# Scores of two units side by side, and an expert output summed per token, in a three-stage transformer pipeline

## The chip, the cores and the metric

The kernel runs on one core of one Trainium2 chip. The metric is the device time of one execution in microseconds. Five engines work in parallel, each on its own instruction list: TensorE (PE) multiplies matrices, VectorE (DVE), ScalarE (ACT) and GpSimd (POOL) work elementwise, and SyncE (SP) issues DMAs. They meet only at semaphores.

## The reference

Sixteen sequences of 512 tokens with 128 channels pass four layers, each added to its input after a layer norm: attention A, expert layer F1, attention B, expert layer F2. F1 and F2 have the same weights.

```python
x = x + _L0_attn_a_ref(_layernorm(x, axis=-1), ...)   # A: 16 heads of 64, a window of 128, bias from R @ b_nd
x = x + _L0_ffn_ref(_layernorm(x, axis=-1), ...)      # F1
x = x + _L0_attn_b_ref(_layernorm(x, axis=-1), ...)   # B: per token, attention among its 16 heads of 8
x = x + _L0_ffn_ref(_layernorm(x, axis=-1), ...)      # F2

# _L0_ffn_ref; rw are the routing weights of each token for 16 experts
q = jnp.einsum('btc,ech,bte->bth', hidden_states, q_proj, rw)   # k and v likewise
scores = jnp.einsum('bqh,bkh->bqk', q, k) * scale               # causal softmax over 512 tokens
ao = jnp.einsum('bqk,bkh->bqh', attn, v)
out = jnp.einsum('bth,ehc,bte->btc', ao, o_proj, rw)            # the expert output
```

The einsums of the expert layer weigh every expert's product by `rw`. It makes no difference whether `ao` is multiplied by the weight ahead of the matmul, or the product behind it.

## The kernel before, in words

**Tiles.** One batch (one sequence) is worked on at a time by each stage: 512 tokens are 4 tiles (NT) of 128. Matmuls that need precision in f16 are done as three: each operand is split into a high part (scaled by SPLIT = 16) and a low part, and high*high, high*low and low*high are summed (`three`, L1254). Results are scaled back by UNSPLIT = 1/256.

**Stages and the pipeline.** Q (norm and bias of A), A, R (routing of F1), F1, B and F2 work at the same time on different batches: LAG says by how many batches each runs behind. `batches` writes three filling bodies, a loop over thirteen bodies with all six stages, and four bodies of a tail in which A is absent. B keeps its data in A's tensors QT, KT and V, so A's first projection waits for B's last add (`br`).

**The order of the work.** `in_order` is a small planner. Every step is listed with its parts in `parts` (engine and microseconds), its predecessors in `needs`, and its banks in `banks_of`; the planner simulates the four engines and picks, among the parts that could start, the one with the longest way left plus the weights in PREFER (PREFER_LATER in the tail). What comes out is one fixed list for each engine. Each engine takes its list in order, and a part that waits holds up all behind it. PSUM has eight banks: S0, S1, TP and OV for Q, A and B; X0 to X3 for R, F1 and F2.

**A's units.** A has 32 units of two heads for one tile of 128 tokens (U = 32, HP = 8 per tile). `heads(u)` gives both heads of a unit in the same half of the 128 partitions; the next unit has the other half. A unit of the first tile sees 128 keys ("early"), the other 24 see 256 ("late"). Its steps: `s` (L1316: PE scores into S0 or S1; L1119: DVE adds the bias, finds the maximum, writes L; L873: ACT exponentials), `t` (L1324: PE transposes; L808: ACT copies to PT), `o` (L1335: PE times V into OV), and once for four units an AO multiply on DVE (L1129). L has three buffers (LOGITS = 3). An f32 matmul shows as two records in the trace, so a unit's scores are four.

**The expert phases.** In F, phase "qkv" makes for each expert e: `bc` (L1370: PE broadcasts the routing weight of e over 128 partitions, by `select`; L1162: DVE multiplies it into the transposed activations; L808: ACT makes the f16 high part; L775: POOL makes the low part), then `mm` (three matmuls each for q, k and v, summed over all 16 experts in X0, X1 and X2). `sc`, `tp` and `av` are the attention. Phase "o" repeats the pattern with the attention output aoT: 16 `bc` and 16 `mm` of one triple each into X1; here every odd expert's low part is made on DVE (L1168). The sum is channel-major, so it is copied (oT), transposed back by four matmuls (`ot`, L1415), and added to the residual res_x or res_y (L1185). After F2, ACT issues the output DMA (L913).

**B.** Its attention is elementwise: products of 1024 columns on POOL (L789, L652) and DVE (L652), sums on DVE (L991). The norm of Q (L998) is on DVE.

Of the kernel before, what the change touches and what calls it, by code (L numbers as in the profile page):

```python
# [39 lines left out]
LOGITS = 3  # L40
# [42 lines left out]

AHEAD = 4
# [32 lines left out]
def banks_of(s):  # L117
# [19 lines left out]
    if k == "bc":  # L137
        return ["X0" if s[2] == "o" and s[3] % 2 else "X3"]
    return {"tr": ["X2"], "gl": ["X1"], "gt": ["X2"], "qkve": ["X0", "X1", "X2"], "vt": ["X3"],
            "av": ["X0"], "oe": ["X1"], "ot": ["X2"]}.get(k, [])  # L140
# [10 lines left out]
def lo_on_dve(phase, e):  # L151
    return phase == "o" and e % 2 == 1

def parts(s):

    stage, k = s[:2]
    if k == "ln":
        return [("dve", 1.3), ("pool", 1.3), ("dve", .8)]  # L160
    if k == "sq":
        return [("dve", .9), ("pool", 1.3)]
    if k == "tr":
        return [("pe", .43), ("act", .5)] + [("dve", .65)] * (stage == "Q")
    if k in ("gt", "bo", "vt", "t", "pt"):
        return [("pe", .43), ("act", .5)]
    if k == "ot":
        return [("pe", .43), ("dve", .65)] + [("act", .1)] * (stage == "F2")
    if k == "r":
        return [("pe", .64), ("act", 1.2), ("dve", .7)]  # L170
    if k in ("qk", "v"):
        return [("pe", .64), ("act", .55)]
    if k == "g":
        return [("pe", .22), ("act", .5)]
    if k == "s":
        return [("pe", .85), ("dve", .75), ("act", .65)]
    if k == "o":
        return [("pe", .43)] + [("dve", .8)] * (s[2] % 4 == 3)
    if k == "pp":
        return [("pe", 1.9), ("dve", .25)]  # L180
    if k == "gl":
        return [("pe", .25), ("dve", .35)] + [("dve", 1.4)] * 4
    if k == "ge":
        return [("act", .2), ("dve", 1.1), ("dve", 1.0)]
    if k == "bc":
        return [("pe", .22), ("dve", .62), ("act", .54), ("dve", .62) if lo_on_dve(*s[2:]) else ("pool", 1.13)]
    if k == "mm":
        return [("pe", .64)] * (3 if s[2] == "qkv" else 1)
    if k == "qkve":
        return [("act", 1.5)]  # L190
    if k == "sc":
        return [("pe", .22 * (s[2] + 1)), ("dve", .2 + .13 * s[2]), ("act", .2 + .11 * s[2])]
    if k == "tp":
        return [("dve", .1), ("act", .3 + .11 * s[2]), ("pe", .11 * (s[2] + 1)), ("act", .2 + .11 * s[2])]
    if k == "av":
        return [("pe", 2.1), ("act", .5)]
    if k == "oe":
        return [("act", .5)]
    if k == "lat":
        return [("pe", .85), ("act", .6)]  # L200
    if k == "bp":
        return [("pe", 1.3), ("act", .4), ("pool", 2.2)]
    if k == "bq":
        return [("pool", 2.0) if s[3] else ("dve", 1.2), ("dve", 1.2)]
    if k == "bx":
        return [("dve", .4), ("dve", .35), ("act", .35), ("dve", .6)]
    if k == "bv":
        return [("pool", 2.0), ("dve", 1.2)] + [("dve", .25)] * s[3]
    assert k == "br"
    return [("pe", 1.3), ("dve", .65)]  # L210
# [6 lines left out]
def needs(s):  # L217
# [7 lines left out]
    elif k == "g":  # L225
        half = s[2] * 4 + s[3]
        return [(("Q", "r", s[3]), 0)] + [(g_step(*divmod(half - 1, 4)), 4.5)] * (s[3] % 2 == 0 and half > 0)
    elif k == "s":
        t, p = divmod(s[2], HP)
        n = [(("A", "v", 3, 1), 0), (g_step(t, p // 4 * 2 + 1), 10)]  # L230
        n += [(("A", "t", s[2] - LOGITS), 0)] * (s[2] >= LOGITS)
# [12 lines left out]
    elif k == "bc":  # L244
        n = [(stage, "gt") if s[2] == "qkv" else (stage, "av")] if maker(stage, s[2], 0) == stage or s[2] == "o" else []
# [4 lines left out]
    elif k == "oe":  # L250
        n = [(stage, "mm", "o", NE - 1)]
# [16 lines left out]
    elif s == ("F2", "ln"):  # L268
        n = [("F1", "ot"), ("B", "br")]
# [5 lines left out]
def frees(s):  # L275

    return 1 if s[1] in ("s", "bc", "sc", "gl", "bp") else len(parts(s)) - 1


def takes(s):  # L280

    if s[1] == "mm" and s[3] == 0:
        return ["X0", "X1", "X2"] if s[2] == "qkv" else ["X1"]
    if s[1] == "o" and s[2] % 4 == 0:
        return ["OV"]
    return [] if s[1] in ("o", "qkve", "oe") else banks_of(s)


def lane(s, n):
# [3 lines left out]
    if engine == "pe":  # L293
        return engine, stage in "QAB", "b" if k in ("bo", "br") else k if k in ("s", "o", "t", "pp", "pt", "bc", "mm", "sc", "tp") else ""
    if engine == "dve" and stage not in "AB":
        return engine, stage in "QAB", "lo" if k == "bc" and n == 3 else ""
# [4 lines left out]
PREFER = {("pe", "g"): 15, ("act", "F2"): 10, ("pe", "B"): 30, ("dve", "tp"): 10, ("act", "Q"): 33, ("pe",  # L301
# [1186 lines left out]
```

## Time and profile before

| | |
|---|---|
| median of 3 runs | 4741.72 us (4737.52 to 4747.27) |
| the profiled execution | 4754.81 us |
| its span | 4753.0 us |
| PE / DVE / ACT / POOL busy | 88% / 55% / 49% / 37% of the span |
| mean granted clock of PE | 0.892 of full speed |

The page tells how the whole span is shared; because the program is a pipeline of equal bodies, one body of the loop, cut into stretches, says more. A busy PE is a modelled figure: matmuls overlap, and their recorded lengths contain the overlap, so the distance between starts or the share in the chain of waits is the better price of one.

### The profile page before, as it was taken

The numbers are of one execution on the slowest core, as the hardware profiler recorded it, in microseconds if no ns is written. First come the engines' busy times: TensorE is split into PE (matmuls) and PEld (weight loads), VectorE is DVE, ScalarE is ACT, GpSimd is POOL, SyncE is SP. The second block draws the span as 40 slices with busy tenths as digits, with TensorE's granted clock in tenths as the row PEclk, the third lists the DMA queues.
The fourth block names the chain that finished last, engine by engine and source line by source line (L and its number), as shares of the span: only waits on it lengthen the run. The fifth ranks groups of instructions, "written<-read, shape, count | busy, mean of one in ns | idle before, by whom it ended". The sixth has DMA issues, their size and how long they took to land.

```text
span 4753.0 us, 69977 instructions
## 1 busy us (share of the span) xinstructions
PE 4174.4 (88%) x20450; PEld 2478.1 (52%) x20450; DVE 2608.9 (55%) x6911; ACT 2319.8 (49%) x5485; POOL 1741.2 (37%) x1444
## 2 busy tenths in 40 slices
PE   3889989899898989989898998989899898987677
PEld 1765646456473645647464564746556464553333
DVE  2222574645657464565646456564655657464665
ACT  3455545364554536456453645645364553633233
POOL 1001252523416252351525235162532516253663
PEclk9778989899898989989898998989899898987788
DMA  5231202021120202112020211201011120100000
GB/s 167 72 98 52 69 32 75 7 71 42 41 72 27 71 15 67 46 41 72 27 70 17 67 46 41 70 30 63 23 58 55 40 69 30 56 28 1 3 1 5
DMA packets 183845, 229.92 MB, mean 48 GB/s; under 512 B 14739, under 2 KB 163598, under 8 KB 166030
## 3 DMA queue, kind: packets, MB, share of 16 engines
q1 hardware_dynamic: 174990, 220.77, 14.0%
q10 hardware_dynamic: 8448, 4.20, 0.3%
q8 instruction: 198, 3.24, 0.3%
q14 instruction: 209, 1.71, 0.1%
HBM read 145.25 MB, written 79.69 MB: 47 GB/s over the span
## 4 chain that ended last, share of the span: by engine, by line
PE 64%; DVE 12%; issue 6%; POOL 5%; ACT 4%; POOLq 0%; DMA 0%; DVEq 0%; ACTq 0%; SPq 0%
PE bank_X L1254 21%; PE bank_S L1316 8%; PE bank_OV L1335 7%; PE bank_X L1370 4%; PE bank_TP L1324 4%; PE bank_S L1254 3%; PE bank_TP L1352 3%; DVE KT L991 2%; DVE a_xn L998 2%; POOL FPT L775 2%; PE bank_X L1409 1%; DVE xs L1162 1%; PE bank_S L1294 1%; POOL V L652 1%; PE bank_S L1427 1%
## 5 line engine op out<-in xcount | busy, mean ns | idle before, releaser
L775 POOL TENSOR_TENSOR FPT<-xs,FPT 128x512 f16<-128x512 f32 x768 | 923.1, 1205 | 2094.3 <-ACT FPT L808 2093.9
L1254 PE MATMUL bank_X<-FPT,wf 128*128 128x512 f16 x6144 | 1587.0, 397 | 58.5 <-POOL FPT L775 45.7
L808 ACT ACTIVATE FPT<-xs 128x512 f16<-128x512 f32 x1024 | 635.8, 628 | 1046.4 <-DVE xs L1162 1042.6
L1254 PEld LDWEIGHTS bank_X<-FPT,wf 128*128 128x128 f16 x6144 | 604.1, 102 | 854.4 <-issue 162.8
L1162 DVE TENSOR_TENSOR xs<-bank_X,f_xT 128x512 f32<-128x512 f32 x512 | 353.1, 690 | 549.2 <-PE bank_X L1370 534.6
L1119 DVE CUSTOM_DVE_ANT_0 L<-bank_S,E 128x256 f32<-128x256 f32 (+1 forms) x1024 | 357.1, 388 | 518.7 <-PE bank_S L1316 313.5
L873 ACT ACTIVATE L<-L,nmx 128x256 f32<-128x256 f32 (+1 forms) x1024 | 483.7, 477 | 214.3 <-DVE nmx L1119 213.7
L1316 PE MATMUL bank_S<-KT,QT 64*128 64x256 f32 (+1 forms) x2048 | 525.7, 399 | 25.4 <-DVE nmx L1119 13.1
L1335 PEld LDWEIGHTS bank_OV<-V,PT 128*128 128x128 f32 x3584 | 472.4, 200 | 54.4 <-ACT PT L808 18.7
L1335 PE MATMUL bank_OV<-V,PT 128*128 128x64 f32 x3584 | 489.5, 281 | 0.0
L1370 PE MATMUL bank_X<-rwT,select 128*128 128x512 bf16 x1024 | 409.6, 407 | 45.9 <-DVE xs L1162 39.2
L1162 DVE TENSOR_TENSOR xs<-bank_X,aoT 128x512 f32<-128x512 f32 x512 | 343.1, 687 | 162.7 <-PE bank_X L1370 142.5
L1316 PEld LDWEIGHTS bank_S<-KT,QT 64*128 64x128 f32 x2048 | 328.3, 203 | 150.7 <-issue 92.1
L808 ACT ACTIVATE PT<-bank_TP 128x512 f32<-128x512 f32 (+1 forms) x512 | 276.6, 540 | 233.2 <-PE bank_TP L1324 232.8
L789 POOL TENSOR_TENSOR QT<-KT,V 128x1024 f32<-128x1024 f32 x128 | 361.2, 2853 | 46.6 <-DVE KT L991 44.6
L1324 PE MATMUL bank_TP<-ident,L 128*128 128x128 f32 x1792 | 309.6, 292 | 30.4 <-ACT PT L808 15.3
L1324 PEld LDWEIGHTS bank_TP<-ident,L 128*128 128x128 f32 x1792 | 218.2, 153 | 93.7 <-issue 48.6
L1370 PEld LDWEIGHTS bank_X<-rwT,select 128*128 128x128 bf16 x1024 | 106.3, 104 | 215.4 <-DVE xs L1162 104.9
L1168 DVE TENSOR_TENSOR FPT<-xs,FPT 128x512 f16<-128x512 f32 x256 | 191.0, 747 | 43.9 <-ACT FPT L808 37.9
L808 ACT ACTIVATE G<-bank_S 128x512 f32<-128x512 f32 x256 | 149.5, 590 | 111.5 <-PE bank_S L1294 106.6
L873 ACT ACTIVATION_READ_ACCUMULATOR L<-L,nmx 128x1 f32 x1024 | 198.1, 193 | 0.0
L652 POOL TENSOR_TENSOR V<-QT 128x1024 f32<-128x1024 f32 x64 | 181.5, 2836 | 4.5 <-POOL QT L759 4.1
(191 smaller groups left out, 5053.4 us busy)
## 6 DMA issues: line engine op xcount, KB each, us to landing
E<-bias_scratch SPq DMA_DIRECT2D x128, 1024.0 KB, 4.8
bias_scratch<-G SPq DMA_DIRECT2D x128, 512.0 KB, 4.5
bias_scratch<-E SPq DMA_DIRECT2D x8, 1024.0 KB, 10.7
res_a<-in_L_attn_a_X SPq DMA_DIRECT2D x16, 256.0 KB, 3.0
out<-res_y ACTq DMA_DIRECT2D x16, 256.0 KB, 4.8
V<-in_L_attn_a_Wq SPq DMA_DIRECT2D x1, 512.0 KB
V<-in_L_attn_a_Wk SPq DMA_DIRECT2D x1, 512.0 KB
V<-in_L_attn_a_Wv SPq DMA_DIRECT2D x1, 512.0 KB
```

Of the source, the lines that this page charges most:

```text
L652: return engine.tensor_tensor(out=W[:, half * 1024:half * 1024 + 1024].rearrange("p (h g d) -> p h g d", g=HB, d=DB), in0=q.unsqueeze(2).t ...
L775: v.tensor_tensor(out=xparts[:, e % 4, 1], in0=xs[:, e % 4], in1=xparts[:, e % 4, 0], op=ALU.subtract).then_inc(lo_pool[g].sem, 1)
L789: v.tensor_tensor(out=W2[:, half * 1024:half * 1024 + 1024].rearrange("p (h d g) -> p h d g", d=DB, g=HB), in0=pb[:, t, half * 128:half * ...
L808: return v.activation(dst, src, ACT.Copy, scale=scale)
L873: i = v.activation(L[:, u % LOGITS, h, lo:], L[:, u % LOGITS, h, lo:], ACT.Exp, bias=nmx[:, u % LOGITS, h:h + 1], scale=-1.0, accum_out=su ...
L1119: i = v.tensor_tensor_reduce(out=L[:, u % LOGITS, h, lo:], in0=bank[n][:, h * 2 * P + lo:(h + 1) * 2 * P], in1=E[:, p // 4, head % 8, lo:] ...
L1162: v.tensor_tensor(out=xs[:, e % 4], in0=filled_bank(bank_of(s))[:, :], in1=(f_xT if phase == "qkv" else aoT)[:, :], op=ALU.mult).then_inc( ...
L1254: last = mm(to, w(i), xv(j), start=start and n == 0, stop=stop and n == 2)
L1316: i = mm(to[:, h * 2 * P + lo:(h + 1) * 2 * P], QT[part, head // 2, cols(t)], KT[part, head // 2, max(t - 1, 0) * P:(t + 1) * P], start=Tr ...
L1324: i = trp(to[:, cols(n)], L[:, u % LOGITS, h, cols(c)], ident[:, :])
L1335: i = mm(bank["OV"][:, head % 8 * DQ:(head % 8 + 1) * DQ], PT[:, u % 2, h * len(keys) + n, :], V[:, kt, head * DQ:(head + 1) * DQ], start= ...
L1370: mm(clear(bank_of(s))[:, :], select[:, s[3], :], rwT[:, :], start=True, stop=True).then_inc(full[g][bank_of(s)].sem, 1)
```

## The change

It has three parts.

**Paired scores.** The PE part of `s` becomes a step of its own, `ss`, for two consecutive units. It issues the four matmuls alternating between the two units, so between the two halves of the partitions and the banks S0 and S1. DVE's and ACT's parts stay one per unit. L has four buffers.

**Token-major expert output.** Phase "o" with its 16 `bc`, 16 `mm`, `oe` and `ot` goes. ACT and DVE make a high and a low part of the attention output once. Sixteen steps `ob` follow (4 token tiles x 4 groups of 4 experts), each a triple of matmuls with a tile of tokens as the stationary operand and the weights of four experts as 512 moving columns, into four banks in turn. DVE then adds each expert's 128 columns, times that token's routing weight, to the residual: 64 `scalar_tensor_tensor` for a stage, each of which waits for the one before by the semaphore out_sum or by a bank's release. The routing weights are kept in a new tensor rw, and the scale UNSPLIT moves into them (`select` is filled with SPLIT / UNSPLIT for it).

**Durations and weights.** Most durations in `parts` are new, and PREFER and PREFER_LATER have some 330 entries in place of about 38, so the order of every engine is another.

```diff
-LOGITS = 3
+LOGITS = 4
...
-        if u < U:
-            s.append(("A", "s", u))
+        if u < U and u % 2 == 0:
+            s += [("A", "ss", u // 2), ("A", "s", u), ("A", "s", u + 1)]
...
+EG = 4
+OUT_BANKS = ["X1", "X2", "X3", "X0"]
+def out_steps(f):
+    return [(f, "ob", t, q) for t in range(NT) for q in range(NE // EG)]
...
-    return s + [(f, "tp", NT - 1), (f, "av")] + experts(f, "o") + [(f, "oe"), (f, "ot")]
+    return s + [(f, "tp", NT - 1), (f, "av")] + out_steps(f)
...
-    if k == "s":
-        return [("pe", .85), ("dve", .75), ("act", .65)]
+    if k == "ss":
+        return [("pe", 1.08 if s[2] >= HP // 2 else .6)]
+    if k == "s":
+        return [("dve", .72), ("act", .97)] if late else [("dve", .6), ("act", .76)]
+    if k == "ob":
+        return [("pe", .65), ("dve", 1.42)] + [("act", .1)] * (s == last_out("F2"))
-        return [("pool", 2.0) if s[3] else ("dve", 1.2), ("dve", 1.2)]
+        return [("pool", 2.85) if s[3] else ("dve", 1.25), ("dve", 1.21)]
...
+    elif k == "ss":
+        last = 2 * s[2] + 1 - LOGITS
+        return [(("A", "v", 3, 1), 0)] + [(("A", "t", last), 0)] * (last >= 0)
...
+                    elif k == "av":
+                        dve.wait_ge(out_hi[g].sem, out_hi[g].at(b, "x"))
+                        split(aoT[:, 1], bank["X0"][:, :], aoT[:, 0]).then_inc(free[g]["X0"].sem, 1)
+                    elif k == "ob":
+                        for j in range(EG):
+                            e = q * EG + j
+                            if j:
+                                dve.wait_ge(out_sum[g].sem, out_sum[g].at(b, (t, e - 1)))
+                            elif q:
+                                wait_step(g, b, (g, "ob", t, q - 1))
+                            i = v.scalar_tensor_tensor(res[:, t], src[:, j * P:(j + 1) * P], rw[:, t, e:e + 1], res[:, t],
+                                                       ALU.mult, ALU.add)
...
+                        for h in range(2):
+                            for u, into in zip(pair, to):
+                                head = heads(u)[h]
+                                part = slice(head % 2 * DQ, head % 2 * DQ + DQ)
+                                i = mm(into[:, h * 2 * P + lo:(h + 1) * 2 * P], QT[part, head // 2, cols(t)],
+                                       KT[part, head // 2, max(t - 1, 0) * P:(t + 1) * P], start=True, stop=True)
...
+                        three(clear(bank_of(s))[:, :], lambda h: aoT[:, h, cols(t)],
+                              lambda h: wf[:, 3, h, q * EG:(q + 1) * EG, :].rearrange("p e c -> p (e c)")
+                              ).then_inc(full[g][bank_of(s)].sem, 1)
```

## Rows read from the trace of the kernel before

**Rows 1.** The page: PE's busy time, and the chain that ended last by engine
```profile
PE 4174.4 (88%) x20450; PEld 2478.1 (52%) x20450; DVE 2608.9 (55%) x6911; ACT 2319.8 (49%) x5485; POOL 1741.2 (37%) x1444
PE 64%; DVE 12%; issue 6%; POOL 5%; ACT 4%; POOLq 0%; DMA 0%; DVEq 0%; ACTq 0%; SPq 0%
```

**Rows 2.** The tile res_a: its load, ns min/median/max, first and last start
```profile
L684 SPq DMA_DIRECT2D res_a<-in_L_attn_a_X x16: 373/383/402, 63.1 to 3932.3; - x16
```

**Rows 3.** Busy by stretch: first and third filling body, tail. Stretch, length, engines, PEclk, DMA
```profile
65.00:228.00 163.00, 138.52 (x672) 100.81 (x672) 36.64 (x165) 80.13 (x217) 1.27 (x2) 0.80 0.24 78
390.00:578.00 188.00, 179.58 (x967) 118.58 (x967) 79.16 (x274) 107.06 (x273) 30.48 (x29) 0.92 0.21 69
4211.00:4753.00 542.00, 401.21 (x1523) 186.29 (x1521) 313.68 (x632) 165.53 (x311) 284.06 (x222) 0.81 0.01 2
```

**Rows 4.** The same view, stretches of one loop body: PE, PEld, DVE, ACT, POOL
```profile
1447.00:1507.00 60.00, 42.45 (x164) 19.48 (x162) 54.06 (x70) 23.48 (x47) 48.77 (x31) 0.84 0.00 1
1507.00:1697.00 190.00, 184.52 (x1013) 118.12 (x1012) 97.08 (x331) 114.20 (x284) 44.49 (x42) 0.95 0.21 69
1605.00:1645.00 40.00, 40.00 (x241) 27.67 (x240) 24.23 (x62) 27.61 (x68) 9.41 (x8) 1.00 0.24 80
1417.00:1696.60 279.60, 254.54 (x1283) 152.04 (x1282) 162.71 (x431) 143.95 (x342) 107.69 (x88) 0.92 0.15 48
```

**Rows 5.** The chain of waits in time, same body: start, us on the chain, what
```profile
1595.78 0.64 PE bank_S L1316 x4
...
1641.19 0.21 PE bank_X L1370
...
1646.37 1.06 PE bank_S L1316 x4
...
1649.82 0.44 PE bank_X L1415 x4
```

**Rows 6.** The timeline of PE: score records of two units together, and of one
```profile
106.69 0.72 PE L1316 MATMUL bank_S<-KT,QT 64*128 64x128 f32 x8 [0.69 <-ACT V L808]
...
1597.37 1.13 PE L1316 MATMUL bank_S<-KT,QT 64*128 64x256 f32 x4
...
1946.05 1.14 PE L1316 MATMUL bank_S<-KT,QT 64*128 64x256 f32 x8
```

**Rows 7.** Groups of instructions by line and shape: count, busy us, mean ns, idle before
```profile
L775 POOL TENSOR_TENSOR FPT<-xs,FPT 128x512 f16<-128x512 f32 x768 | 923.1, 1205 | 2094.3 <-ACT FPT L808 2093.9
L808 ACT ACTIVATE FPT<-xs 128x512 f16<-128x512 f32 x1024 | 635.8, 628 | 1046.4 <-DVE xs L1162 1042.6
L873 ACT ACTIVATE L<-L,nmx 128x256 f32<-128x256 f32 x768 | 383.7, 505 | 164.3 <-DVE nmx L1119 163.7
L789 POOL TENSOR_TENSOR QT<-KT,V 128x1024 f32<-128x1024 f32 x128 | 361.2, 2853 | 46.6 <-DVE KT L991 44.6 <-ACT KT L923 2.0
L1162 DVE TENSOR_TENSOR xs<-bank_X,aoT 128x512 f32<-128x512 f32 x512 | 343.1, 687 | 162.7 <-PE bank_X L1370 142.5 <-ACT aoT L808 17.4
L1168 DVE TENSOR_TENSOR FPT<-xs,FPT 128x512 f16<-128x512 f32 x256 | 191.0, 747 | 43.9 <-ACT FPT L808 37.9
L1135 DVE TENSOR_TENSOR res_a<-bank_TP,res_a 128x128 f32<-128x128 f32 x64 | 18.6, 291 | 111.8 <-PE bank_TP L1352 111.8
```

**Rows 8.** The tile res_y: the 128-wide operation with two scalars per partition
```profile
L998 DVE TENSOR_SCALAR f_xn<-res_y,ln_f x64: 336/341/348, 691.6 to 4663.0; 128x128 f32<-128x128 f32 x64
```

**Rows 9.** The timeline of DVE in the tail: two steps of a chain
```profile
4668.46 0.22 DVE L990 TENSOR_TENSOR gt<-gt,g 128x64 f32<-128x64 f32 x1
4668.72 0.23 DVE L990 TENSOR_TENSOR gt<-gt,rank 128x64 f32<-128x64 f32 x1
```

**Rows 10.** The timelines of ACT and DVE: both ends of the last output phase
```profile
4728.56 0.60 ACT L808 ACTIVATE aoT<-bank_X 128x512 f32<-128x512 f32 x1 [4.00 <-PE bank_X L1409]
...
4749.58 0.69 DVE L1185 TENSOR_TENSOR res_y<-bank_X,res_y 128x512 f32<-128x512 f32 x1 [2.35 <-PE bank_X L1415]
```

**Rows 11.** The timeline of DVE in the same body: Q's four normalizations
```profile
1469.27 8.47 DVE L998 TENSOR_SCALAR a_xn<-res_a,ln_a 128x128 f32<-128x128 f32 x4
```

More of the change, by code:

```diff
@@ L148 @@
 USES = {g: {b: [s for s in STEPS[g] if b in banks_of(s)] for b in (A_BANKS if g in "QAB" else F_BANKS)} for g in STEPS}
-def lo_on_dve(phase, e):
-    return phase == "o" and e % 2 == 1
 def parts(s):
     stage, k = s[:2]
+    late = k in ("s", "t", "o") and s[2] >= HP
     if k == "ln":
-        return [("dve", 1.3), ("pool", 1.3), ("dve", .8)]
+        return [("dve", 1.3), ("pool", 1.3), ("dve", 1.2)]
     if k == "sq":
-        return [("dve", .9), ("pool", 1.3)]
+        return [("dve", 1.2), ("pool", 1.3)]
@@ L163, in parts @@
     if k == "tr":
[L164 to L168, printed above, removed]
+        return [("pe", .5), ("act", .6)] + [("dve", .69)] * (stage == "Q")
+    if k in ("gt", "bo", "vt", "pt"):
+        return [("pe", .47), ("act", .6)]
+    if k == "t":
+        return [("pe", .45), ("act", .6)] if late else [("pe", .24), ("act", .38)]
@@ L249, in needs @@
         n = [(stage, "mm", "qkv", NE - 1)]
-    elif k == "oe":
-        n = [(stage, "mm", "o", NE - 1)]
+    elif k == "ob":
+        n = [(stage, "av")]
     elif k == "sc":
@@ L474, in stack_kernel @@
         FPT = sb("FPT", [P, NT, TOK])
-        aoT = sb("aoT", [P, TOK])
-        oT = sb("oT", [P, TOK])
+        aoT = sb("aoT", [P, 2, TOK], f16)
+        rw = sb("rw", [P, NT, NE])
         def flat(t):
@@ L804, in _ @@
                    + [probs, a_hi, r_act, b_exp, y_out] + list(gate_exp.values()) + list(f_probs.values())
-                   + list(x_hi.values()) + list(f_norm.values()))
+                   + list(x_hi.values()) + list(f_norm.values()) + list(out_hi.values()))
             def copy(dst, src, scale=1.0):
@@ L875, in body @@
                         i.then_inc(probs.sem, 1)
-                    elif k in ("tr", "gt", "vt", "av", "oe", "bo"):
+                    elif k == "av":
+                        copy(aoT[:, 0], filled_bank(bank_of(s))[:, :], SPLIT).then_inc(out_hi[g].sem, 1)
+                    elif k in ("tr", "gt", "vt", "bo"):
                         n = bank_of(s)
@@ L1042, in weigh @@
                 then(v.reciprocal(S(8), S(7)))
-                then(tt(A(4), A(3), wide(S(8)), ALU.mult))
-                then(v.tensor_copy(gb[:, 0], A(4)))
+                then(v.scalar_tensor_tensor(rw[:, :, :], A(3), UNSPLIT, wide(S(8)), ALU.mult, ALU.mult))
+                then(v.tensor_copy(gb[:, 0], rw[:, :, :]))
             def is_last(b):
@@ L1072, in body @@
                     if s == ("A", "pp", NT - 1):
-                        assert all(batch[f] is None or (f, "ot") in done for f in F)
+                        assert all(batch[f] is None or last_out(f) in done for f in F)
                         hand_on(batch)
@@ L1156, in body @@
                         phase, e = s[2:]
-                        if phase == "o" and e == 0:
-                            wait_step(g, b, (g, "av"))
                         if e >= 4:
@@ L1373, in body @@
                         phase, e = s[2:]
-                        n, j = (f"X{part}", part) if phase == "qkv" else ("X1", 3)
+                        n, j = f"X{part}", part
                         if part == 0:
```

478 lines of the change are left out of this document (402 added, 76 removed), and 5 rows, old and new, of the table PREFER.

## The prediction

> **What bounds the kernel now.** I read the page's first and fourth parts first: TensorE (PE) is busy 88% of the span and carries 64% of the chain that ended last, VectorE (DVE) 12%, GpSimd (POOL) 5% [rows 1]. That is an average over very different stretches, so the next step was to find the loop's period. The load of `res_a` is issued once per batch; the loop's thirteen bodies lie between 578.7 (its first) and about 4211, and the last of its issues is at 3932.3, so one body takes (3932.3 - 578.7) / 12 = 279.5 us. The sixteen issues run from 63.1 to 3932.3 [rows 2]. Ahead of the loop lie three filling bodies, the first of 163 us (the second is like it), the third of 188, and behind it a tail of 542 us without stage A [rows 3].
>
> Then I cut one loop body (1417 to 1696.6) into stretches [rows 4]. Two kinds are seen. From 1447 to 1507, stage B's attention and F1's expert phase, DVE is busy 54.1 of 60 us and POOL 48.8, PE only 42.5: B holds QT, KT and V, so A can't start before B ends. From 1507 to 1697 PE is nearly saturated, 184.5 of 190 us, while DVE is at 97 of 190. So PE work taken out of the last 190 us should be worth nearly its size, and work taken from the first 90 us little. PE's idle and its half clock are the other reserve: in this body it idles 279.6 - 254.5 = 25 us and is granted 0.92 of 2.4 GHz, which is some 279.6 x 0.08 x 2 = 45 us at the 1.2 GHz level.
>
> **Paired scores.** Today a unit's scores (2 heads, 4 instruction records) hold PE's chain for 1.06 us [rows 5]. Consecutive units use the two halves of the array's rows (partitions 0 to 63, 64 to 127) and different banks. Where two units already stand next to each other, the trace has eight records: 1.14 us for eight late ones against 1.13 for four, and 0.72 for eight early ones [rows 6], where a lone early unit holds the chain for 0.64 [rows 5]. So the second unit of a pair is free, and this is no guess. In loop bodies mostly only the first early pair is joined; four late pairs are in the thirteen. The change joins all: 12 late pairs x (2 x 1.06 - 1.07) = 12.6, less 0.3 for those joined already, plus 3 early pairs x 0.64 [rows 5] = 1.9 us: 14.2 us of PE per body. What it costs: a pair waits until both S banks are free, so PE hands DVE two units at once and none for a while; the fourth L buffer keeps ACT's exponentials and the transposes going. DVE and ACT work per unit is unchanged.
>
> **Token-major expert output.** Removed for each F stage: 16 broadcast matmuls at 0.21 and four transposes at 0.44 together, 3.8 us of PE [rows 5]; 16 DVE multiplies (687 ns), 8 DVE subtractions (747), 8 POOL subtractions (1205) and 16 ACT copies (628) [rows 7], the residual add (0.69) [rows 10] and one ACT copy of its result. Left equal: 48 f16 matmuls of 512 columns (16 x 3, as now), in place. Added: one DVE split of the attention output (as a 512-wide multiply, 0.69) and 64 DVE operations of 128x128, PSUM by a column of rw plus the residual, each waiting on the one before. None such is in the trace. The nearest row is the 128x128 add of res_a, 291 ns [rows 7]; a 128-wide operation with two scalars per partition takes 341 [rows 8]. A chained operation starts 0.26 us after its predecessor of 0.22 to 0.23 [rows 9], so 0.03 to 0.04 comes on top. Bounds 0.32 to 0.38 each; I take 0.33, nearer to the add because it too reads PSUM: 64 x 0.33 = 21.1, with the split 21.8 us against 11.0 + 6.0 + 0.7 = 17.7 now. DVE +4.1 per F stage (bounds +3.5 to +7.3), POOL -9.6, ACT about -10.6.
>
> The same 512 columns cost 4 x 291 = 1164 ns in quarters and 691 in one piece: 158 ns per instruction and 1.04 ns per column fit both [rows 7]. The Trainium skill, "VectorE: DVE Perf Modes", section on the TRN2 errata, says that a read-write bubble is paid per instruction and advises tiles of 512 elements or more; by that rule 64 quarter-wide operations are the wrong direction, and the rows agree on the size of the loss.
>
> Where does this land? F2's output phase (about 1605 to 1645) has DVE at 24.2 of 40 us, some 17 of them the phase's own; with the new work it is 29 to 32 of 40, so it fits below the PE work if A's units fill PE. F1's phase (1500 to 1528) is tighter, since Q's steps and B's last add share DVE; there PE can take A's 24 projections, and I charge 1 us per body. In the tail nothing covers it. The last output phase runs from the aoT copy at 4728.56 to the end of the add at 4750.27, 21.7 us [rows 10]. New: copy 0.6, split 0.7, first three matmuls 0.8, gaps 0.2, 64 x 0.33: 23.4 us, +1.7, or +5 at 0.38. Five such phases (F1, F2, and three alone): +8.5 to +25; I take +10.
>
> **New durations and priorities.** All four engines' orders come out of a planner whose costs and weights change; the trace can't show the outcome. What it can show is the room. Costs that were far off are corrected: ACT's exponentials of a unit 0.65 against two of 0.505, POOL's multiply 2.0 against 2.85 [rows 7]. Against a gain stands the stretch 1447 to 1507, which DVE and POOL hold whatever the order. For it: Q's four normalizations there take 8.5 us of DVE, beside POOL's multiplies, where the same size undisturbed takes 4 x 0.34 [rows 8, 11]. Bounds: 12 us recovered (half of the idle 25), 10 us lost (a pair or a chained step ahead of B's work in a fixed queue). I take 3 us recovered.
>
> **The sum** for one loop body: PE -14.2 - 2 x 3.8 = -21.8. I count 85% of it: the saturated stretch is busy for 184.5 of 190 us, but F1's part lies at the edge of the DVE-bound stretch, and a less loaded PE waits more for probabilities and banks. -18.5, DVE +1, order -3: -20.5 us, so a period of 259. Loop: 13 x -20.5 = -266. Filling bodies: in the first two several pairs are joined already and PE idles 25 of 163 us, -8 each; the third also has F1, -14: -30. Tail +10. Together -286. No DMA is moved or added, and SP's waits are by the same steps; only the last output's DMA is issued from ACT after the last accumulation, not after the add. The profiled execution took 4754.81 us (span 4753.0), so 4469; the median of the runs is 13.1 lower, so 4455 us.
>
> **Rivals.** (1) Only part arrives: the fixed orders put the pair ahead of something that DVE or POOL still owes, so that the pairing's 14.2 turns into waiting for the second S bank. Left: 0.85 x 7.6 - 1 + 3 = 8.5 per body, 110 in the loop, the fill 4, the tail +10: about 4637. The same time comes out if pairing works and the order loses 10. For it: every score matmul waits on banks that DVE frees, and the planner's times are not the chip's. Against: DVE is at half load where A runs. Intermediate values, 4520 to 4680, 0.18. This is also the case in which the change doesn't do what it says (in full).
> (2) All arrives: 21.8 in full and 12 of the idle, 33 per body: 430 + 40 less 10, about 4280; between it and the forecast, 4280 to 4370, 0.15. For it: the idle and the half clock are large, and ACT and POOL are relieved of 21 and 19 us per body. Against: B's stretch.
> (3) Slower: the F stream becomes the longest chain. If the DVE accumulations lengthen both output phases by the upper 7.3 us and F1's output, F2 and R's routing, in series on the X banks, then set the period, the PE saving is unused: 279.5 + 14.6 = 294.1; 13 x 14.6 = 190 plus 25 in the tail: about 4955. It decides from the point at which an output phase takes longer than the 28 and 40 us that it has now (F1 1500 to 1528, F2 1605 to 1645). Against: the sum of DVE work there (29 to 32 of 40). The skill's rule on small tiles, cited above, is the reason to keep it: 0.10. A weaker form, in which PE waits in these phases and the granted clock falls, costs less: 10 more us at 1.2 GHz are 5 us of work, 65 in all, and leaves the sign.
> (4) Gains and losses cancel within 0.2%, about what a measurement of this kernel can tell from no change: 0.02.
>
> **Chances.** Forecast 4455, own range 4370 to 4520: 0.55. Range for 8 in 10: 4350 to 4620. Faster 0.88, same 0.02, slower 0.10.
>
> **What would show it.** Right: L1316's successor has eight records in 1.1 us everywhere; period 255 to 263; DVE about 171 us per body, POOL 88, ACT 122; a chained accumulation every 0.33; PE still 90% busy. Wrong: accumulations at 0.38 or more and PE waiting for an output bank (rival 3); DVE's waits for the scores grown, PE's waits for DVE's bank releases in the list (rival 1); a DVE- and POOL-bound stretch well under 60 us (rival 2).

## The result, and the profile after

| | before | after |
|---|---|---|
| median | 4744.5 us of 4 runs (4737.52 to 4757.99) | 4615.05 us of 4 runs (4598.32 to 4627.75) |
| profiled execution / its span | 4754.81 / 4753.0 us | 4621.28 / 4619.5 us |
| first body of the loop starts | 578.7 us | 531.8 us |
| period of the loop | 279.5 us | 272.4 us |
| from the end of the loop to the end | 541.2 us | 546.3 us |

The ratio of the medians is 0.9722, with a 95% interval of 0.9681 to 0.9762: faster by 2.8%, some 130 us. The forecast was 4455, a gain of 287. The time lies inside the range of 4350 to 4620, but near its upper end: 130 us of the expected 287 came. Against the forecast for the profiled execution (4469) 152 us are missing. The period is 13.4 us longer than the 259 of the sum, which is 174 us in thirteen bodies. Of this 22 us were made good by luck, since nobody had argued for them: the fill gained 17 more than charged, and the tail lost 5 less.

Page of after: its busy times, and the chain that ended last by engine (against [rows 1]).

```profile
PE 3835.5 (83%) x19810; PEld 2316.8 (50%) x19810; DVE 2766.8 (60%) x8191; ACT 2008.8 (43%) x4941; POOL 1435.3 (31%) x1188
...
PE 53%; DVE 23%; issue 7%; DMA 5%; ACT 3%; POOL 2%; DVEq 0%; POOLq 0%; SPq 0%; ACTq 0%
```

PE lost 339 us of work, but the span only 133.5: its busy share fell from 88% to 83%, and DVE's part in the chain rose from 12% to 23%.

After, the tile `res_a`: the register move ahead of each load in the loop, count, ns, first and last start (against [rows 2]; the period in the table is (last - first) / 12).

```profile
L1021 SPq MOVE res_a<-in_L_attn_a_X x13: 29/29/37, 531.8 to 3800.8; - x13
```

After, busy time by stretch of one body: stretch, length, PE, PEld, DVE, ACT, POOL, granted clock of PE, DMA share, GB/s (against [rows 4]). The last line is the whole body.

```profile
1349.00:1399.00 50.00, 49.84 (x188) 24.00 (x189) 23.03 (x47) 11.11 (x19) 32.61 (x35) 0.81 0.02 6
1399.00:1439.00 40.00, 18.10 (x57) 8.40 (x55) 36.58 (x46) 15.30 (x33) 28.05 (x10) 0.66 0.00 1
1439.00:1469.00 30.00, 29.57 (x138) 13.56 (x137) 24.79 (x75) 16.11 (x27) 1.26 (x2) 1.00 0.34 106
...
1549.00:1589.00 40.00, 39.85 (x293) 30.39 (x292) 33.78 (x123) 22.41 (x67) 0.00 (x0) 1.00 0.32 106
1589.00:1621.40 32.40, 22.30 (x142) 16.99 (x141) 21.07 (x95) 12.04 (x30) 8.31 (x10) 0.83 0.07 19
...
1349.00:1621.40 272.40, 234.00 (x1246) 139.61 (x1247) 174.54 (x527) 125.03 (x308) 89.86 (x74) 0.89 0.15 50
```

The work is as forecast: PE has 20.5 us less in a body (254.5 to 234.0; forecast 21.8), POOL 18, ACT 19 less, DVE 12 more. But PE idles 38.4 us of the body where it idled 25.1 before, and most of that lies in two places: 21.9 of the 40 us from 1399 on, and 10.1 of the last 32.4. The granted clock of the body fell as well, from 0.92 to 0.89, with 0.66 in the stretch in which PE idles most; what the clock alone cost, no run separates.

The first place in detail. After, the waits of PE over the whole span: bank and line, what it waited for, total us, times, longest.

```profile
PE bank_X L1748 <- DVE fm L1525: 203.2, 29, 10.7
```

Before, this wait in the same view:

```profile
PE bank_X L1395 <- DVE fm L1175: 43.2, 26, 5.5
```

It is the longest in after's list, and the wait of step `sc`, PE's scores of an expert layer. They take two banks in turn, so the scores of a tile of tokens need the bank that DVE frees when it has reduced the scores of two tiles before. The wait grew by 160 us. After, the timeline of PE at F1's scores in the same body: start, us, what, and in brackets the idle time ahead and its cause.

```profile
1392.62 7.93 PE L1604 MATMUL bank_X<-FPT,wf 128*128 128x512 f16 x36
...
1401.81 0.82 PE L1748 MATMUL bank_X<-qkvT 128*128 128x128 f32 x4
1412.68 1.65 PE L1748 MATMUL bank_X<-qkvT 128*128 128x384 f32 x2 [10.05 <-DVE fm L1525]
1418.70 2.08 PE L1748 MATMUL bank_X<-qkvT 128*128 128x512 f32 x2 [4.37 <-DVE fm L1525]
```

And DVE's timeline in the same microseconds:

```profile
1391.80 1.22 DVE L989 TENSOR_TENSOR V<-QT 128x1024 f32<-128x1024 f32 x1
...
1400.74 0.76 DVE L1329 TENSOR_TENSOR KT<-KT,QT 128x256 f32<-128x256 f32 x1
...
1402.56 2.69 DVE L989 TENSOR_TENSOR V<-QT 128x1024 f32<-128x1024 f32 x1
...
1407.53 2.90 DVE L1329 TENSOR_TENSOR KT<-KT,QT 128x256 f32<-128x256 f32 x1
...
1412.32 0.29 DVE L1525 CUSTOM_DVE_ANT_0 xs<-bank_X,fmask 128x128 f32<-128x128 f32 x1
...
1415.24 3.06 DVE L1329 TENSOR_TENSOR KT<-KT,QT 128x128 f32<-128x128 f32 x2
1418.22 0.41 DVE L1525 CUSTOM_DVE_ANT_0 xs<-bank_X,fmask 128x256 f32<-128x256 f32 x1
```

The scores of the first two tiles are ready at about 1402.6. The reduction that frees their bank takes 0.29 us, but stands in DVE's fixed list behind B's products and sums, and starts at 1412.32; the second, of 0.41 us, at 1418.22. PE has nothing to put into the gap: F1's expert products have all gone by (the record of 36 matmuls ends at 1400.5), and A can't start while B holds QT, KT and V. While two small reductions stand late in a list, PE waits 14.4 us, with the granted clock at 0.66.

The place in the list is not the whole of it. Two of DVE's operations ahead of the reductions are longer here than shortly before: 2.69 us against 1.22 for the product of 1024 columns, 2.90 against 0.76 for the addition of 256. By these lines they put the first reduction back by an estimated 3.6 of its 9.7 us.

The second place is the start of the next expert phase. PE has only its broadcasts left, of which four wait about 0.8 us each for ACT or DVE; then the first product waits for POOL. That is together 6.5 of the 10.1 us:

```profile
1618.22 4.02 PE L1604 MATMUL bank_X<-FPT,wf 128*128 128x512 f16 x9 [3.36 <-POOL FPT L1112]
```

One wait went away. Q's normalizations take 0.34 us each in the median, where they took 2.38 before, and PE's wait for them (`a_xn`) fell from 85.2 us to 9.4. Before, and after:

```profile
PE bank_S L1282 <- DVE a_xn L998: 85.2, 15, 8.1
```

```profile
PE bank_S L1632 <- DVE a_xn L1337: 9.4, 2, 8.1
```

### The profile page after: what moved, and what is told of

It reads as the page before. It is cut to its first block, busy times and chain, and to the rows that moved or that the text cites. A ratio compares the mean times of both kernels' runs of the same rounds, so it can differ in the third digit from the quotient of the medians.

```text
span 4619.5 us, 68709 instructions
## 1 busy us (share of the span) xinstructions
PE 3835.5 (83%) x19810; PEld 2316.8 (50%) x19810; DVE 2766.8 (60%) x8191; ACT 2008.8 (43%) x4941; POOL 1435.3 (31%) x1188
## 4 chain that ended last, share of the span: by engine, by line
PE 53%; DVE 23%; issue 7%; DMA 5%; ACT 3%; POOL 2%; DVEq 0%; POOLq 0%; SPq 0%; ACTq 0%
PE bank_X L1604 21%; PE bank_OV L1688 5%; DVE res_x L1515 4%; PE bank_S L1667 3%; DVE res_y L1515 3%; DVE KT L1330 3%; PE bank_X L1723 3%; PE bank_TP L1677 3%; DMA bias_scratch<-G 2%; DMA E<-bias_scratch 2%; PE bank_S L1604 2%; PE bank_TP L1705 2%; PE bank_X L1762 2%; DVE L L1459 2%; DVE V L989 2%
## 5 line engine op out<-in xcount | busy, mean ns | idle before, releaser
L1604 PE MATMUL bank_X<-FPT,wf 128*128 128x512 f16 x4608 | 1143.8, 396 | 41.6 <-POOL FPT L1112 41.6
L1112 POOL TENSOR_TENSOR FPT<-xs,FPT 128x512 f16<-128x512 f32 x512 | 600.3, 1177 | 963.2 <-ACT FPT L1145 959.3
L1604 PEld LDWEIGHTS bank_X<-FPT,wf 128*128 128x128 f16 x4608 | 462.1, 102 | 635.4 <-issue 158.3
L1145 ACT ACTIVATE FPT<-xs 128x512 f16<-128x512 f32 x512 | 321.8, 628 | 665.9 <-DVE xs L1500 663.9
L1604 PE MATMUL bank_X<-wf,aoT 128*128 128x512 f16 x1536 | 402.9, 386 | 56.2 <-DVE res_y L1515 22.0
L1515 DVE SCALAR_TENSOR_TENSOR res_y<-bank_X,rw,res_y 128x128 f32<-128x128 f32 x1024 | 355.6, 350 | 80.3 <-PE bank_X L1604 39.0
L1515 DVE SCALAR_TENSOR_TENSOR res_x<-bank_X,rw,res_x 128x128 f32<-128x128 f32 x1024 | 355.1, 350 | 49.5 <-PE bank_X L1604 3.6
L1667 PE MATMUL bank_S<-KT,QT 64*128 64x256 f32 (+1 forms) x2048 | 288.9, 406 | 33.8 <-ACT G L1145 21.4
L1748 PE MATMUL bank_X<-qkvT 128*128 128x128 f32 (+3 forms) x256 | 110.4, 550 | 203.4 <-DVE fm L1525 203.2
L1723 PE MATMUL bank_X<-rwT,select 128*128 128x512 bf16 x512 | 218.6, 427 | 59.6 <-DVE xs L1500 46.0
L1667 PEld LDWEIGHTS bank_S<-KT,QT 64*128 64x128 f32 x2048 | 185.1, 209 | 109.3 <-issue 43.2
```

Source lines behind the costliest of these rows:

```text
L1112: v.tensor_tensor(out=xparts[:, e % 4, 1], in0=xs[:, e % 4], in1=xparts[:, e % 4, 0], op=ALU.subtract).then_inc(lo_pool[g].sem, 1)
L1145: return v.activation(dst, src, ACT.Copy, scale=scale)
L1515: i = v.scalar_tensor_tensor(res[:, t], src[:, j * P:(j + 1) * P], rw[:, t, e:e + 1], res[:, t], ALU.mult, ALU.add)
L1604: last = mm(to, w(i), xv(j), start=start and n == 0, stop=stop and n == 2)
L1667: i = mm(into[:, h * 2 * P + lo:(h + 1) * 2 * P], QT[part, head // 2, cols(t)], KT[part, head // 2, max(t - 1, 0) * P:(t + 1) * P], start= ...
L1723: mm(clear(bank_of(s))[:, :], select[:, s[3], :], rwT[:, :], start=True, stop=True).then_inc(full[g][bank_of(s)].sem, 1)
```

## The experiments

In the expectations, theory D is that the chained sums make the F stream the critical one; theory O, that the new order leaves PE idle in B's stretch; theory P, that a pair of scores waits for its second bank.

The results together, ratio against the kernel before on the same chip:

| kernel | median us | ratio (95%) | loop starts | period |
|---|---|---|---|---|
| quarter_sums | 4495.08 | 0.9494 (0.9465 to 0.9523) | 511.9 | 269.3 |
| two_sums | 4549.32 | 0.9595 (0.9569 to 0.9621) | 527.6 | 269.3 |
| old_planner | 4821.74 | 1.0179 (1.0146 to 1.0211) | 541.7 | 284.6 |
| pairs_alone | 4585.39 | 0.9672 (0.9647 to 0.9697) | 533.1 | 270.7 |
| tokens_alone | 4894.73 | 1.0347 (1.0317 to 1.0376) | 566.4 | 289.1 |
| new_planner_alone | 4992.23 | 1.0544 (1.0525 to 1.0563) | 554.7 | 300.7 |
| unpaired | 4920.6 | 1.0384 (1.0364 to 1.0404) | 572.5 | 293.5 |
| tokens_quarter | 4591.08 | 0.9688 (0.9648 to 0.9729) | 558.6 | 271.8 |
| unit_order | 4612.57 | 0.9732 (0.9692 to 0.9771) | 519.4 | 272.7 |
| pairs_replanned | 4533.96 | 0.955 (0.952 to 0.958) | 520.0 | 268.0 |
| after_replanned | 4483.23 | 0.9472 (0.9453 to 0.9491) | 514.5 | 263.3 |
| two_replanned | 4412.51 | 0.9293 (0.9263 to 0.9323) | 516.8 | 259.8 |

### Are the chained sums the bound?

Only one expert of four is summed (quarter_sums; the output is then not the reference's):

```diff
-                        for j in range(EG):
-                            e = q * EG + j
...
+                        e = q * EG
...
+                        v.scalar_tensor_tensor(res[:, t], src[:, 0:P], rw[:, t, e:e + 1], res[:, t],
...
```

> The changed kernel with one accumulation in four: of the four experts of a bank only the first is added to the residual, three are left out, so the output is not the reference's; all matmuls and the orders of all engines are the same. VectorE loses 96 operations of about 0.39 us per loop body. Theory D (the chained sums, at 0.39 us and not 0.33, make the stream F1's output, F2, R the longest chain, so that TensorE stands idle at the end of a body): the period falls from 272 us by 15 or more, to 257 or less, and the whole to about 4400. Theory O (the new order idles TensorE in B's stretch whatever the sums cost): the output phases get shorter but the period falls by less than 5 us, the whole stays above 4540.

Two accumulators in turn, so that a sum waits on the one before the last, and one add for each tile at the end (two_sums):

```diff
+                        acc = f_sq
...
+                            to = (acc if j % 2 else res)[:, t]
+                            if e == 1:
+                                i = v.tensor_scalar(to, part_of, by, None, ALU.mult)
+                            else:
+                                i = v.scalar_tensor_tensor(to, part_of, by, to, ALU.mult, ALU.add)
...
+                            i = v.tensor_tensor(out=res[:, t], in0=res[:, t], in1=acc[:, t], op=ALU.add)
```

> The changed kernel with two accumulators: odd experts are summed in a second tile (the free xs), and added once per tile of tokens, so each accumulation waits for the one two before it and not for its predecessor. Orders unchanged. Theory D: an operation starts 0.29 to 0.30 us after the last one in place of 0.39, an output phase alone lasts 19 to 20 us in place of 25, the period falls by 5 to 10 us and the whole to 4480 to 4550. Theory O: the phases shorten the same way, but the whole stays within 30 us of 4615.

In the loop, D fell: with three quarters of the sums gone the period is only 3.1 us shorter (272.4 to 269.3), and with two accumulators it is just as much shorter. Of the 130 us by which the span of quarter_sums is shorter (4619.5 to 4489.4), 40 are in the loop, 70 in the tail and 20 in the fill. The wait for `fm` stands unchanged in both, with 205.8 us in quarter_sums and 205.7 in two_sums. O is right on the period, but not on the whole: it said above 4540 for quarter_sums (4495) and within 30 us of 4615 for two_sums (4549, inside D's 4480 to 4550), because fill and tail gained more than either theory gave them. Outside the loop the chained sums do count.

What one chained sum costs is read in the last output phase, where nothing else runs. After, the timeline of DVE:

```profile
4589.37 0.69 DVE L1284 SCALAR_TENSOR_TENSOR aoT<-bank_X,aoT 128x512 f16<-128x512 f32 x1 [9.05 <-ACT aoT L1145]
4591.62 25.12 DVE L1515 SCALAR_TENSOR_TENSOR res_y<-bank_X,rw,res_y 128x128 f32<-128x128 f32 x64 [1.56 <-PE bank_X L1604]
```

The same phase of two_sums, three neighbours:

```profile
4527.87 0.34 DVE L1522 SCALAR_TENSOR_TENSOR res_y<-bank_X,rw,res_y 128x128 f32<-128x128 f32 x1
4528.13 0.34 DVE L1522 SCALAR_TENSOR_TENSOR xs<-bank_X,rw,xs 128x128 f32<-128x128 f32 x1
4528.38 0.34 DVE L1522 SCALAR_TENSOR_TENSOR res_y<-bank_X,rw,res_y 128x128 f32<-128x128 f32 x1
```

25.12 / 64 = 0.39 us for a sum that waits on its neighbour, and a start every 0.26 where it need not: an operation of 0.34 to 0.35 lets an independent follower begin 0.09 before it ends, a dependent one 0.04 after. The Trainium skill, "VectorE: DVE Perf Modes", section on the TRN2 errata, speaks of a read-write bubble paid per instruction; the direction agrees, but in these rows a third of the step hung on the dependence. That this part is the page's bubble isn't shown.

### Which part does what?

The change with the durations and weights of before (old_planner):

```diff
-PREFER = {'A': 9, 'B': 48, 'F1': 9, ...
+PREFER = {("pe", "g"): 15, ("act", "F2"): 10, ("pe", "B"): 30, ...
...
-        return [("pool", 2.85) if s[3] else ("dve", 1.25), ("dve", 1.21)]
+        return [("pool", 2.0) if s[3] else ("dve", 1.2), ("dve", 1.2)]
```

> The changed kernel with the durations and the weights of before (steps that before lacked keep their new durations). Theory O: the old order keeps TensorE busier in B's stretch, so this is faster than the changed kernel, at 4480 to 4560. Theory D: the same sums are as long, and the order only moves the idle: 4600 to 4720.

Before, with the pairing alone (pairs_alone; durations and weights of before):

```diff
-LOGITS = 3
+LOGITS = 4
...
-        if u < U:
-            s.append(("A", "s", u))
+        if u < U and u % 2 == 0:
+            s += [("A", "ss", u // 2), ("A", "s", u), ("A", "s", u + 1)]
...
```

> The kernel before with paired scores and four L buffers alone, durations and weights of before. My price of the pairing, 14.2 us of TensorE per body of which 85% count: 12 us per body and 8 in each filling body, 4744 - 180 = 4565. If the pairing turns into waiting for the second bank (theory P), the whole is 4690 or more.

old_planner without the pairing, so before with the token-major output alone (tokens_alone):

```diff
-LOGITS = 4
+LOGITS = 3
...
-        if u < U and u % 2 == 0:
-            s += [("A", "ss", u // 2), ("A", "s", u), ("A", "s", u + 1)]
+        if u < U:
+            s.append(("A", "s", u))
...
```

> The kernel before with the token-major output alone: scores unpaired, three L buffers, durations and weights of before. TensorE loses 7.6 us per body, VectorE gains 2 x (25.1 + 0.7 - 17.7) = 16. Theory D: no gain, the output phases and the tail are longer: 4740 to 4820. If the sums are hidden below TensorE's work: 4744 - 13 x 6.5 + 10, about 4670.

Before, with the new durations and weights alone (new_planner_alone):

```diff
-PREFER = {("pe", "g"): 15, ("act", "F2"): 10, ("pe", "B"): 30, ...
+PREFER = {'A': 9, 'B': 48, 'F1': 9, ...
...
```

> The kernel before, neither paired nor token-major, with the durations and the weights of the changed kernel. Theory O: slower than before, 4780 to 4900, since the weights were found for other steps and push F1's experts ahead of B. Theory D: the order is not to blame, 4700 to 4760.

After, without the pairing (unpaired; the diff of tokens_alone on after):

> The changed kernel with the pairing undone (one step of scores per unit, three L buffers), token-major output, new durations and weights. If the pairing brings its 12 us per body in the changed kernel: 4615 + 13 x 12 + 20, about 4790. If theory D holds and the F stream sets the period, the pairing is partly wasted and this is only 4650 to 4700.

Pairing alone gives 155 us (4740 to 4585). The token-major output alone loses 155 and the new weights and durations alone 250, both more than any expectation had, and unpaired (4921) is 130 above the higher of its two. old_planner undoes only durations and weights and is 207 us slower than after: O had the place right, but not that the old order would serve this work better. Three parts of +155, -155 and -250 make a gain of 130 together: they don't add up. The reading is that a set of weights fits one set of steps. unpaired shows it in a wait of PE's scores: 107.6 us for DVE's release of S banks (`nmx`, 17 times), which in after is 2.9.

The same list of waits says where the wait for `fm` comes from. It is 203 to 206 us in every kernel with after's durations and weights, whatever its steps: after, quarter_sums, two_sums, unit_order, unpaired and new_planner_alone, which has the steps of before. It is 20 to 43 us in every kernel with those of before: before, pairs_alone, tokens_alone, tokens_quarter and old_planner. So the order makes this wait, and neither the pairs nor the sums do. It isn't the only price of an order: old_planner has 37.2 us of it and is still the slower one.

### Where does the token-major output lose its time?

tokens_alone, the timeline of DVE at F1's output phase:

```profile
1511.73 1.20 DVE L1000 TENSOR_REDUCE KT<-QT 128x64 f32<-128x1024 f32 x1
...
1514.05 25.19 DVE L1185 SCALAR_TENSOR_TENSOR res_x<-bank_X,rw,res_x 128x128 f32<-128x128 f32 x64 [1.11 <-PE bank_X L1274]
1539.16 0.28 DVE L999 TENSOR_TENSOR KT<-KT,QT 128x128 f32<-128x128 f32 x1
1539.36 1.41 DVE L1118 SCALAR_TENSOR_TENSOR RT<-PT,neg_parts,L 128x512 f16<-128x512 f16 x2
```

tokens_alone, its busy times in that stretch (columns as above):

```profile
1514.00:1539.00 25.00, 11.70 (x46) 3.31 (x43) 21.92 (x64) 0.12 (x1) 0.00 (x0) 0.98 0.00 1
```

And its PE timeline there, one output product of many with its wait:

```profile
1518.92 0.82 PE L1274 MATMUL bank_X<-wf,aoT 128*128 128x512 f16 x3 [0.79 <-DVE res_x L1185]
```

In this order all 64 sums are one block of DVE's list, ahead of B's last addition into KT. PE has 11.7 us of work in 25, its output products at DVE's pace, and ACT and POOL nothing. A's projections can't fill the gap, since B holds their tensors until the addition behind the block is done. If this is the loss, it must go with the block; so tokens_alone with one sum of four (the diff of quarter_sums):

> The kernel with the token-major output alone and before's weights (4895 us, period 289.1), with one accumulation in four; three of four experts are left out of the output sum. Here the 64 sums of F1 stand in one block of 25 us on VectorE ahead of B's last step. If that block is what costs (VectorE's fixed queue), its 25 us become about 10, bound by TensorE: period 272 to 276, the whole near 4650. If the order does harm apart from the block, the period stays above 283.

tokens_quarter, the same block: ns min/median/max of a sum, first and last start:

```profile
L1181 DVE SCALAR_TENSOR_TENSOR res_x<-bank_X,rw,res_x x16: 333/351/353, 1451.7 to 1461.3; 128x128 f32<-128x128 f32 x16
```

It lasts 10 us, as expected, so it is 15.2 us shorter. The period falls from 289.1 to 271.8, by 17.3 us, so the block accounts for most of it. The whole, 4591, is 59 us below the expected 4650. The same removal in after's order was worth 3.1: there B's work is ahead, and the sums lie beside A's projections (1439 to 1469, PE 29.6 of 30). So the length of DVE's work set the price only where the list put it ahead of what others waited for.

### Pairing: does the alternation matter?

unit_order issues a pair's matmuls unit by unit:

```diff
-                        for h in range(2):
-                            for u, into in zip(pair, to):
+                        for u, into in zip(pair, to):
+                            for h in range(2):
```

> The changed kernel with the four score matmuls of a pair issued unit by unit (both heads of the first, then both of the second) and not in turns. In the kernel before, joined pairs stood in that order and overlapped, so no difference is expected: 4600 to 4630. If the alternation is what makes them overlap, the pair takes about 2 us again: over 4750.

4612.57 against 4615.05, no difference. Two units one behind the other are joined as well as four matmuls in turn. P fell for after: the waits of PE's scores for `nmx` come to 2.9 us in the whole span (13.1 before). In pairs_alone, under the old weights, they rose to 29.2 us, some 1 us a body. After, the timeline and the chain of waits at one pair (against [rows 5, 6]):

```profile
1510.58 1.13 PE L1667 MATMUL bank_S<-KT,QT 64*128 64x256 f32 x8
```

```profile
1510.65 1.06 PE bank_S L1667 x8
```

Eight records hold the chain no longer than four did before, as forecast. The Trainium skill, "TensorEngine Tiling (Array Packing)", section "Theoretical Speedup", gives up to 2x for a small dimension of 64 or less; 1.06 us for two units that cost 1.06 each agrees.

### Is it the order? The same work under weights made for it

If the wait for `fm` is an accident of the weights, other weights must remove it with no step changed. For three structures I let the weights change at random, with the shortest body and tail in the planner's own simulation as the aim. Steps, banks and waits are those of after, of two_sums and of pairs_alone. In addition DVE's part of `ob` got a length nearer to the measured one. The diff is that of after_replanned; in two_replanned the length is 1.05, and 1.32 for the last group of a tile, and in pairs_replanned all durations are those of after:

```diff
-        return [("pe", .65), ("dve", 1.42)] + [("act", .1)] * (s == last_out("F2"))
+        return [("pe", .65), ("dve", 1.57)] + [("act", .1)] * (s == last_out("F2"))
...
-PREFER = {'A': 9, 'B': 48, 'F1': 9, ...
+PREFER = {...
```

> The changed kernel, its sums in one chain as they are, with their measured duration (a step of four 1.57 us in place of 1.42) and weights searched anew for it: the share of the order alone. If the order is the larger part of the shortfall: 4480 to 4530, with a period of 262 to 265, and the two accumulators are worth some 90 us on top (two_replanned 4413). If the chain of the sums is: 4570 to 4610.

> Two accumulators as in two_sums, the planner told of it (a step of four sums 1.05 us in place of 1.42) and the weights searched anew for it. If what is left of the shortfall is the order (TensorE's hole in B's stretch and at the end of a body, theory O): the period falls from 269 to 260 or less and the whole to 4400 to 4470. If the hole comes from B's VectorE and GpSimd work whatever the order: 4520 to 4550.

> Paired scores on the channel-major output of before, the durations of the changed kernel and weights searched anew for it, the counterpart of the changed kernel without the token-major part. If the token-major output is worth its 7.6 us of TensorE once the order fits it, this is slower than the changed kernel, at 4620 to 4680. If it costs as much as it saves, this is at 4540 to 4615.

after_replanned (4483, period 263.3) and two_replanned (4413, period 259.8) came out in the ranges of theory O. pairs_replanned (4534) did not: it is 6 us below the range for an output that costs as much as it saves, and far from 4620 to 4680. Both of its ranges were set against the 4615 of after, and against after_replanned the token-major output does gain. after_replanned is 132 us faster than after with the same instructions in another order. after_replanned, PE's waits for `fm`:

```profile
PE bank_X L1483 <- DVE fm L1260: 48.3, 18, 3.2
```

after_replanned, busy by stretch of one body (columns as above; the last line is the body):

```profile
1304.40:1347.00 42.60, 37.04 (x140) 17.97 (x142) 22.70 (x44) 12.12 (x21) 27.26 (x31) 0.84 0.00 1
1347.00:1387.00 40.00, 27.91 (x107) 13.48 (x104) 35.95 (x54) 16.77 (x35) 33.55 (x14) 0.83 0.26 79
...
1537.00:1567.70 30.70, 24.86 (x165) 20.59 (x165) 16.37 (x64) 13.84 (x38) 4.71 (x4) 0.88 0.04 11
...
1304.40:1567.70 263.30, 232.37 (x1230) 142.75 (x1237) 169.97 (x514) 124.58 (x308) 88.99 (x72) 0.90 0.16 51
```

And its PE timeline at the same wait:

```profile
1366.24 3.23 PE L1483 MATMUL bank_X<-qkvT 128*128 128x384 f32 x4 [3.18 <-DVE fm L1260]
```

The wait falls from 203.2 to 48.3 us, by 155, beside a span shorter by 141. The first two reductions of this body start at 1365.90 and 1366.11, ahead of B's last additions. PE's work in a body is the same (232.4 against 234.0); in the stretch that DVE and POOL hold, it now does 27.9 of 40 us in place of 18.1, at a clock of 0.83 in place of 0.66. That removing this one wait accounts for all of the gain isn't shown: the last 30 us of the body lost 4 us of idle time too, and every other place moved.

The same steps under different weights and the durations that go with them, medians in us (what a row leaves empty wasn't run):

| steps | before's weights | after's weights | made for the steps |
|---|---|---|---|
| those of before | 4744.5 | 4992 | |
| with pairs | 4585 | | 4534 |
| with token-major output | 4895 | 4921 | |
| with both | 4822 | 4615 | 4483 |
| both, two accumulators | | 4549 | 4413 |

two_replanned, at 4412.51 us (0.9293), is faster than both kernels. Under fitted weights the token-major output is worth 51 us on top of the pairs, and 122 with two accumulators. Two things stay open. Each structure had one search, so a part of such a difference can be the luck of the search. And the steps of before got no new search, so it isn't known how much of the 132 us a search gives to any steps; pairs got 51 from theirs (4585 to 4534).

## Why the prediction was right or wrong

**What bounds the kernel.** Right: two kinds of stretches, and PE's work out of the second kind comes back in large part. The 85% of the sum were too much under the old weights (8.8 us of 14.2 in pairs_alone) and near under new ones (11.5 in pairs_replanned). PE's idle time in the first kind was seen, but taken as something that could shrink; it grew.

**Paired scores.** The mechanism was right: in the body after, each of the 12 late pairs has eight records in 1.13 or 1.14 us, and there is next to no wait for the second bank. The size was too high: pairs_alone took 8.8 us out of a body, against 12.1 (0.85 of 14.2), and 155 us in all, against the 180 that were expected of it.

**Token-major output, the work.** PE's, POOL's and ACT's parts were right within 2.5 us of a body. The price of one chained sum was too low: 0.39 us, where I had taken 0.33 with 0.38 as the upper bound. The bound rested on a chained step of 64 columns between SBUF tensors, 0.03 to 0.04 behind its predecessor [rows 9]. That gap measured right (0.39 - 0.35); the error is in the duration, 350 ns, where I took the two-input add of 291 [rows 7] for the nearer row and it was the operation with two scalars, 341 [rows 8]. So 64 sums are 25.1 us and not 21.1. (The 691 ns of the prediction's comparison with one 512-wide operation isn't in [rows 7]; [rows 10] has 0.69 us, and the trace 692 ns for that add.) It cost little in the loop (two_sums: 3.1 us of a body, in after's order), and stood in the tail inside its allowance of 10: the tail grew by 5.

**"There PE can take A's 24 projections."** Wrong for the order of before, and I charged 1 us where tokens_alone lost 9.6 a body net of what the removed PE work gave. A's projections wait for B's last add, and B's last adds stood behind the 64 sums. The price decided by DVE's load of the phase (29 to 32 of 40 us) left out who is queued behind. In after's order it was right: there B's last addition (1438.51) stands ahead of the sums, and PE is busy 29.6 of the next 30 us.

**The order.** This is the step that failed: "I take 3 us recovered", within bounds of 12 recovered and 10 lost. With the step counts and PE's work as forecast, PE's idle time of a body rose from 25.1 to 38.4 us, by 13. The sum had charged 4 of these elsewhere (the 15% that it didn't count, and 1 for DVE). So the order lost 9 us by the idle time, and 10.4 by the period (279.5 - 18.5 + 1 + 10.4 = 272.4), where 3 recovered were taken: that is at the bound. A recovery did come, from the normalizations of Q that the prediction names: 76 us less of PE's wait for `a_xn`, nearly 6 a body. But 160 us more of the wait for `fm` outweigh it: two reductions of F1's scores behind B's products and sums, 14.4 us of the body shown. The run that keeps the work and changes only lengths and weights comes to 4483 us, 132 of the 160 that were missing, and 28 from the forecast. That this is so near is partly luck: its period is 4.3 us longer than the forecast 259 (56 us in all), and fill and tail make good 44 of it.

The bound of 10 us came from one pair or one sum standing in the wrong place. It nearly held here, but not by its reason, and as a bound for orders it is too narrow: the same steps lie 132 us apart (4615 and 4483) or 339 (4822 and 4483) by durations and weights alone, and the periods of old_planner and after_replanned are 21 us apart.

**Rivals.** (1) gave 4637 and also named "if pairing works and the order loses 10": that is what happened, mostly by a bank that DVE freed late, though F's and not the second S bank. It had 0.18 with its neighbours; more was due to it, since "the trace can't show the outcome" was said of the order and then a value taken for it. (2) was wrong for this kernel, and the fastest of all runs (4413) is still above its 4280 to 4370. (3) didn't come; tokens_alone has a period near its own (289 against 294), but by another path: B's last addition behind the sums, and not the length of F1's output, F2 and R in series. (4) played no part.

## What to carry to other kernels

Where each engine takes a fixed list, price an edit by what stands behind it in every list, not by the load of the phase: a 0.29 us reduction held PE for 10 us, and three quarters of the sums cost 17 us of a period in one place and 3 in another. If a change brings new weights for a planner, its parts can't be priced one by one: give the order a range as wide as the idle time that it could create, and compare structures only under weights made for each. After such a change look first for the one wait that grew in the list of waits.

## What the hardware showed that was not expected

A DVE sum of 128x128 from PSUM (scalar_tensor_tensor) had a start-to-start time of 0.39 us when it waited on its neighbour and 0.26 when it waited on the one before that, at 350 and 342 ns of its own. Two accumulators in turn were worth 66 us in after's order (4615 to 4549) and 71 in the fitted one (4483 to 4413), for one more add a tile.

B's small additions stretch as Q's normalizations did before [rows 11]. After, two lines of DVE's timeline, and POOL's at the first of them:

```profile
1427.67 1.65 DVE L1329 TENSOR_TENSOR KT<-KT,QT 128x128 f32<-128x128 f32 x1
...
1438.51 0.28 DVE L1329 TENSOR_TENSOR KT<-KT,QT 128x128 f32<-128x128 f32 x1
```

```profile
1420.74 11.21 POOL L1126 TENSOR_TENSOR QT<-KT,V 128x1024 f32<-128x1024 f32 x4 [2.93 <-DVE KT L1330]
```

The same addition took 1.65 us beside POOL's products and 0.28 after them. So an order decides also how long an operation lasts, which the planner's fixed durations don't hold. That the two engines contend for something is a reading of this; no run took POOL's work away.
